# The first attention step makes its weights and logit copies ahead of both candidate searches

## The diff under test

In the first step (R = 1) the exchange moves ahead of the candidate search of tile 0, so both searches follow it. In the second step the order of the calls stays the same. No operation, shape or buffer changes.

```diff
@@ -926,10 +926,10 @@
                 dve_advance(dve, p, r)
                 if r == 2:
                     dve_exchange(dve, k, o, first, last)
-            dve_candidates(dve, p, 0, main)
             if R == 1:
                 dve_exchange(dve, k, o, first, last)
-            dve_candidates(dve, p, 1, main)
+            for q in range(G):
+                dve_candidates(dve, p, q, main)
             dve_walk(dve, p, main)
             dve_close(dve, k, p, first)
```

## What the kernel has to compute

```python
def _adj_from_feats(Xa, W1, W2, W3):
    logits = (Xa @ W1) @ W2 @ (Xa @ W3).T / TAU
    idx = jnp.argsort(-logits, axis=1)
    vals = jnp.take_along_axis(logits, idx, axis=1)
    csum = jnp.cumsum(jax.nn.softmax(vals, axis=1), axis=1)
    k_i = jnp.sum(csum < P_NUC, axis=1) + 1          # P_NUC = 0.9
    keep = ...                                       # rank < k_i
    return jax.nn.softmax(jnp.where(keep, logits, -jnp.inf), axis=1)

for s in range(2):
    A = _adj_from_feats(Xa, W1, W2, W3)
    Xf = Rf @ Xf                                     # Rf, Rb: normalised adjacency
    Xb = Rb @ Xb
    Xa = A @ Xa
    Z = Z + (Xf @ U1[s] + Xb @ U2[s] + Xa @ U3[s])
# then layer norm, and a second layer: A @ hidden / deg
```

## Where the time went without the edit

| | |
|---|---|
| time, median of 3 runs | 4383.27 us (4381.56 to 4385.89) |
| the profiled execution's own time | 4381.56 us |
| its span | 4379.8 us |
| granted TensorE clock, mean | 0.882 |
| TensorE matmul busy | 3145.5 us (72%) |
| VectorE busy | 3007.7 us (69%) |
| ScalarE busy | 1597.5 us (36%) |
| GpSimd busy | 298.3 us (7%) |

### Profiler output for the unedited kernel

The page is one execution under the profiler, slowest core; times in us unless marked ns, Lnnn a source line. Parts: engine busy times, 40 slices in busy tenths (PEclk is TensorE's granted clock), DMA queues, the critical chain, the costliest instruction groups (busy, mean ns, idle before and its releaser), DMA issues. The chain is left out here.

```text
span 4379.8 us, 59063 instructions
## 1 busy us (share of the span) xinstructions
PE 3145.5 (72%) x17028; PEld 2194.0 (50%) x17028; DVE 3007.7 (69%) x7458; ACT 1597.5 (36%) x1611; POOL 298.3 (7%) x167
## 2 busy tenths in 40 slices
PE   1888864367667686855759984838989897592888
PEld 0666652246455464631435552525555555471677
DVE  2333354888988889639988898888888885157400
ACT  2333242456455564522323441414444343211100
POOL 1666500000000000000000000000000000002000
PEclk9999987688888888988979997969999999796999
DMA  4999941000000000014424542414445454331244
GB/s 149 379 379 387 369 151 48 2 4 4 4 5 4 4 4 4 7 51 125 128 82 145 151 127 67 145 54 141 148 143 152 143 151 120 104 99 56 70 140 135
DMA packets 375470, 501.85 MB, mean 115 GB/s; under 512 B 30848, under 2 KB 231872, under 8 KB 375232
## 3 DMA queue, kind: packets, MB, share of 16 engines
q1 hardware_dynamic: 366016, 487.07, 33.9%
q10 hardware_dynamic: 9216, 12.59, 0.8%
HBM read 356.93 MB, written 142.61 MB: 114 GB/s over the span
## 5 line engine op out<-in xcount | busy, mean ns | idle before, releaser
L55 PE MATMUL a_ps_o<-VF,a_WT 128*128 128x256 f32 x4096 | 926.0, 380 | 0.0
L55 PEld LDWEIGHTS a_ps_o<-VF,a_WT 128*128 128x128 f32 x4096 | 777.5, 191 | 121.0
L503 ACT ACTIVATE a_WT<-a_ps_t 128x512 f32<-128x512 f32 x512 | 295.0, 596 | 1374.9 <-PE a_ps_t L405 1372.1
L55 PE MATMUL a_ps_s<-a_ring 128*128 128x512 f16 x3072 | 734.1, 380 | 42.3 <-DMA a_ring<-fbs_d 35.0
L55 PE MATMUL a_ps_l<-KH,QS 128*128 128x512 f16 x512 | 246.0, 481 | 680.5 <-DVE a_E L555 670.3
L603 DVE SCALAR_TENSOR_TENSOR a_work<-a_E,a_point 128x4096 f32<-128x4096 f32 x128 | 573.9, 4483 | 9.8
L55 PE MATMUL sx_ps<-V,sx_hl 128*128 (+2 forms) x3072 | 372.3, 278 | 161.2 <-POOL sx_hl L1146 137.4
L55 PEld LDWEIGHTS a_ps_s<-a_ring 128*128 128x128 f16 x3072 | 291.2, 98 | 367.4 <-DMA a_ring<-fbs_d 68.1
L55 PEld LDWEIGHTS a_ps_l<-KH,QS 128*128 (+1 forms) x512 | 58.0, 113 | 823.2 <-DVE a_E L555 745.2
L55 PEld LDWEIGHTS sx_ps<-V,sx_hl 128*128 128x128 f16 x3072 | 293.6, 99 | 239.8 <-issue 158.5
L405 PE MATMUL a_ps_t<-ident,a_factor 128*128 128x128 f32 x2048 | 317.2, 292 | 85.2 <-ACT a_WT L503 59.1
(11 more groups left out here) (239 smaller groups left out, 3397.3 us busy)
## 6 DMA issues: line engine op xcount, KB each, us to landing
a_ring<-fbs_d SPq DMA_DIRECT2D x544, 256.0 KB, 3.1
sx_raw<-adj_t_in SPq DMA_DIRECT2D x128, 512.0 KB, 7.3
hl_d<-sx_hl SPq DMA_DIRECT2D x128, 512.0 KB, 7.2
a_ring<-hl_d SPq DMA_DIRECT2D x512, 128.0 KB, 2.9
pat_d<-sx_pat SPq DMA_DIRECT2D x128, 256.0 KB, 6.5
sh_raw<-pat_d SPq DMA_DIRECT2D x128, 256.0 KB, 2.6
VF<-rows_d SPq DMA_DIRECT2D x16, 512.0 KB, 7.1
fb_d<-a_second ACTq DMA_DIRECT2D x32, 256.0 KB, 2.0
```

The costliest lines, as they stand in the source:

```text
L55: return nc.tensor.matmul(out, lhsT, rhs, start=start, stop=stop, skip_group_check=True)
L503: act.activation(WT[:, m % HC], ps_t[:, m % TS], ACT.Copy).then_inc(wT_copied, 1)
```

## Timing with the edit

The kernel needs nearly the same time, 0.15% less.

| | before | after |
|---|---|---|
| time, median of 20 runs each | 4385.51 us (4380.91 to 4392.56) | 4379.39 us (4371.80 to 4385.97) |
| ratio, 95% interval | | 0.9985 (0.9979 to 0.9992) |
| the profiled execution's span | 4379.8 us | 4373.6 us |
| granted TensorE clock, mean | 0.882 | 0.883 |
| TensorE, VectorE, ScalarE busy | 3145.5, 3007.7, 1597.5 us | 3144.2, 3008.0, 1599.1 us |

The kernel is faster by 0.15%, about 6.6 us by the ratio (the two medians lie 6.1 us apart), and the interval reaches from 3.5 to 9.2 us. The busy times are the same within 1.6 us: nothing was made cheaper, something waits less.

A forecast was written before the change was run, and what follows sets the result against it. VectorE was taken to set the pace in the first attention step, with nothing gained in the middle turns and 5.5 us in the last: 4383.3 - 5.5 = 4377.8 us, predicted as 4378 us, range 4371 to 4385.

The forecast's parts named there:

- The middle turns give nothing: First attention step, 14 middle turns: VectorE does the same sum of work between exchanges, so nothing was expected from them.
- The factors are ready for the earlier weights: Last turn: the last factor pass ended at 1779.0, the moved search began at 1777.41; the second factor is wanted 4.4 us later.
- In the last turn ScalarE was late, and the threshold becomes the limit: Last turn: ScalarE came to the threshold of 1811.01 at 1817.62, 6.6 us late; now it would start at about 1811.0.
- Of the 6.6 us, 1.1 is lost again: Last turn: ScalarE's second pass wants the fraction, written at 1815.78 + 0.17 instead of 1814.8, taking back 1.1 us.
- The whole gain is the 5.5 us by which those copies come earlier: End of the last turn: the last weights' copies, at 1832.74 before, come 5.5 us earlier; the total falls by that.
- The upset that was feared: Logits' matmuls in their new place meet a lower clock; twice the 29.0 us wait, about 4407 us; slower by over 0.2%: 0.1.

## Looking back

### Why the prediction was right, and which term was too large

The main cause: in the last turn of the first attention step ScalarE was 6.6 us late for the last threshold, because it still had to copy the transposed weights of the previous tiles, and those copies can only follow the weights that VectorE makes. With the weights 10.0 us earlier ScalarE is idle when the threshold comes. VectorE's wait for the next factor falls from 9.11 to 3.71 us, and the stretch from the last threshold to the end of the step falls from 59.3 to 55.0 us. Changing the last turn alone gave 55.2 us there and a total ratio of 0.9985 (0.9976 to 0.9994), the same ratio as the whole change. A gain of 5.5 us in all was forecast, from this place alone.

- *The middle turns give nothing, as VectorE does the same work in either order.* Held. With every turn but the last changed, the ratio was 0.9996 (0.9987 to 1.0005); this run changed the first turn too, of which the forecast said nothing. The stretch from the first statistics step to the last threshold shows no effect of the order either. It took 1062.4, 1060.5 and 1062.3 us in the three kernels whose first 15 turns were the old ones, and 1061.1, 1061.0 and 1063.1 us in the three where they were the new ones.
- *The factors are ready for the earlier weights.* Held. Among VectorE's waits of the changed kernel between 860 and 1790 us none is for the factors; the largest, for the logits, is 27.3 us in total against 29.0. In the last turn the last of these factor passes ended at 1768.63 us, and the weights began at 1773.42.
- *In the last turn ScalarE was late, and the threshold becomes the limit.* Held, from both sides. With the last weights 10 us later than before, the factor pass started 16.6 us after the threshold and the kernel took 10.1 us more by the ratio. With them 8.8 us earlier than in the changed kernel, ScalarE idled 12.15 us instead of 3.24 and the stretch stayed at 55.2 us. So the gain has a knee: once the 6.6 us of lateness are gone, the rest of the 10.0 us only makes ScalarE idle.
- *Of the 6.6 us, 1.1 is lost again, because the second factor pass has to wait for the share of ties (the fraction).* Held: the second factor pass starts after 1.06 us of idle time, and the last weights' copies start 16.3 us after the threshold in place of 21.7, 5.4 us earlier, where 5.5 was forecast.
- *The whole gain is the 5.5 us by which those copies come earlier.* Too large at the end of the step: 4.3 us are left there. The prediction stopped its sum at the first of these copies and took all behind it to keep its length, and the transposes behind it became 1.1 us longer. Before, TensorE went straight from the previous products to the first eight transposes of the next tile. Now it has run out of work and waits for the weights, and its transposes meet a lower clock.

The total hit the range, but it bears out little by itself. The range, 4371 to 4385 us, also holds the 4383.3 us of no change at all, and the gain by the ratio, 6.6 us, lies on the other side of the forecast 5.5 than the 4.3 of the stretch. What bears out the mechanism are the stretches, not the closeness of the total.

The point on the transposes in TensorE's rows, before and then after (transposes of the first of the two last tiles and the products behind them):

```profile
1830.74 1.04 PE L405 MATMUL a_ps_t<-ident,a_factor 128*128 128x128 f32 x8
...
1837.06 13.98 PE L55 MATMUL a_ps_o<-VF,a_WT 128*128 128x256 f32 x64
```

```profile
1820.24 1.83 PE L405 MATMUL a_ps_t<-ident,a_factor 128*128 128x128 f32 x8 [3.05 <-DVE a_factor L793]
1824.01 4.92 PE L405 MATMUL a_ps_t<-ident,a_factor 128*128 128x128 f32 x24 [1.94 <-ACT a_WT L503]
1828.77 13.98 PE L55 MATMUL a_ps_o<-VF,a_WT 128*128 128x256 f32 x64
```

And the windows over these transposes, before and then after (window, its length, busy time and count of TensorE, its weight loads, VectorE, ScalarE, GpSimd; then granted clock, DMA share, GB/s):

```profile
1830.70:1837.00 6.30, 4.30 (x33) 3.33 (x32) 4.42 (x1) 5.54 (x9) 0.00 (x0) 1.00 0.06 21
```

```profile
1820.00:1829.00 9.00, 6.79 (x34) 5.52 (x35) 4.61 (x2) 7.46 (x10) 0.00 (x0) 0.62 0.04 15
```

The mean granted clock is 0.62 instead of 1.00 (the levels are 1.2 and 2.4 GHz), after an idle time of 3.05 us. The first eight transposes take 1.83 us instead of 1.04, which costs nothing, as they end at 1822.07 and ScalarE begins to copy them only at 1823.37. The price is in the 24 transposes behind them: 4.92 us after, and before 1833.38 to 1837.22 with the pauses between them, 3.84 us. So from ScalarE's first copy of this tile to the products it takes 1828.77 - 1823.37 = 5.4 us after and 1837.06 - 1832.74 = 4.3 us before: the 1.1 us that were given back. The kernel before has the same in its last turn where TensorE starts from idle: behind 14.44 us of idle time, at a mean clock of 0.68 over the transposes, it took 5.1 us from ScalarE's first copy to the products. The Trainium skill, TensorE: Matmul & The Clock Gate, section "Why this matters for your kernels", warns that a pause between bursts of matmuls brings the slow clock back; the rows here agree, with 0.62 in this window. No run kept TensorE busy in that pause, so that the clock alone makes the 1.1 us is read from the rows and not shown by an experiment. The price goes no further, as the products behind run at a granted clock of 1.00 again: 13.98 us in both.

What stays open: the ratio says 6.6 us, the stretch 4.3. The interval, 3.5 to 9.2 us, holds the 4.3, and code that is the same in both kernels moved by -2.7 and +2.1 us between the two profiled executions, so the other 2 us need no cause; none was shown. In the other runs the two lie closer: with the last turn's weights 10 us later the two rose by 10.1 and 10.0 us, and with them earlier still they fell by 4.4 and 4.1 us.

The upset that was feared, a lower granted clock for the logits' matmuls in their new place with twice the waits and some 4407 us, did not come: VectorE waited 27.3 us for the logits, not 58.

### What to carry to other kernels

In a loop bounded by one engine, the order of that engine's work changes nothing in the middle as long as the other engines' work arrives in time; look at the last turn, where the other engines have to run out. There, ask which of two inputs an engine waits for last, and expect the gain of an earlier one to stop at the other: here only 6.6 of the 10.0 us could count. Follow the sum to the end of the stage and not to the first instruction that comes earlier: here 5.5 us at the first copy were 4.3 us at the end, behind a TensorE that had become idle and started again at a lower clock.

### What the runs showed of the hardware

In the kernel before TensorE had no pause between a 14 us burst of products and the next transposes: the granted clock was 1.00, and the first eight transposes took 1.04 us. In the changed kernel it was idle for 3.05 us there, the mean granted clock over the tile's transposes was 0.62, and the first eight took 1.83 us. With the last turn alone changed it was idle for 2.83 us, the mean was 0.61, and the eight took 1.37 us. With the weights earlier still it was idle for 11.97 us, the mean was 0.52, and the eight took 1.97 us. The stretch from the threshold to the end of the step was 55.0, 55.2 and 55.2 us in these three: the longer pause cost next to nothing more.
